# A graph network in four layers: the third and fourth layer's edges in one pass, with 30 dense blocks between the passes

## The chip, the cores and the metric

One core of a Trainium2 chip runs the whole program; everything is float32. The metric is device time in microseconds (us) of one execution, input rows in HBM to output rows in HBM. The engines are TensorE (PE), VectorE (DVE), ScalarE (ACT), GpSimd (POOL) and SyncE (SP); here POOL does nothing but issue indirect DMAs, and SP issues all plain ones.

## The reference

Four graph layers over 100,000 nodes of 64 features and 25,000 edges `(src, dst)`, sorted by `dst`. After each layer, `x = layernorm(x + layer(x))`.

```
layer 0: msg = mlp([x[src], x[dst], edge_attr]); agg = segment_sum(msg, dst); out = mlp([x, agg])
layer 1: out = segment_sum(x[src], dst) @ W.T + b
layer 2: s1, s2 = sums of x and x*x over a node's features, plus those of all its sources
         n = (deg + 1) * 64; mean = s1 / n; std = sqrt(clip((s2 - n*mean*mean) / (n - 1), 0))
         nodes without an edge: mean = 0, std = 0; out = gamma * (x - mean) / (std + 1e-5) + beta
layer 3: msg = relu([x[dst], x[src] - x[dst]] @ W_edge + b_edge)
         out = where(finite, segment_max(msg, dst), 0) + x @ W_res + b_res
```

## The kernel before

The work has two streams.

**Dense blocks.** 100 blocks of 1,000 rows go through all four layers as if no node had an edge, and their result is stored to `out`. One call of `dense_step` moves five blocks by one stage each: `dense0` (load, transposes, first products of layer 0), `dense0_out`, `dense1`, `dense2`, `dense3`. Each stage ends in `norm`: square on ACT, reduction on DVE, root on ACT, reciprocal and product on DVE.

**Edges.** The 25,000 edges are 200 tiles of 125, taken in 25 steps (`STEPS`) of two chunks `c = 0, 1` of four tiles each (500 edges). Each layer is a pass over all edges. For each edge a pass computes the new row of the edge's target (right at the last edge of a target's run) and the row of its source as a node without edges, and stores both side by side in a table `edge_rows`. POOL gathers source rows from the table of the layer before (`sources`, by index `source_all`). A running scan on DVE sums or maximises along a run of equal `dst`. The last pass scatters the rows of nodes with edges into `out` (`results`), so it must come after all dense blocks are stored.

Phase 0 does layer 0 of the edges and one dense block per step; POOL issues 24 indirect DMAs per step (16 gathers of `x`, 8 scatters to `slot_table`). Phase 1 does layer 1 and two dense blocks per step, POOL 8 gathers from `slot_table` (`slots`) and 8 of source rows. Phase 2 does layer 2 and one dense block per step, POOL 8 gathers. Phase 3 has only layer 3, POOL 8 gathers and 8 scatters per step. Between passes all rows of a table must have landed.

On every engine the order is written out: `in_turn` runs a list of chains round by round, one piece (up to a `yield`) of each chain per round, and `order` (PE, DVE) and `act_order` (ACT) give the order of the chains. An engine waits in its order; what stands behind a waiting instruction waits too. POOL and SP have their own straight lists. `again` keeps a single buffer from being written before its last reader is done.

Of the kernel before, what the change touches and what calls it, by code (L numbers as in the profile page):

```python
# [16 lines left out]
def build_gnn(nc, x, src, dst, edge_attr, mW1, mb1, mW2, mb2, uW1, ub1, uW2, ub2,  # L17
# [5 lines left out]
    f32 = mybir.dt.float32  # L23
# [8 lines left out]
    P = 125  # L32
# [13 lines left out]
    N_PLAIN = 11  # L46
    STAT_STEPS = (6, 7)
# [4 lines left out]
    tables = [nc.dram_tensor(f"edge_rows_{l}", (E, D2), f32, kind="Internal").ap() for l in range(3)]  # L52
# [9 lines left out]
    with ctx:  # L62
# [10 lines left out]
        ones2 = sb("ones2", [128, 2])  # L73
# [13 lines left out]
        w_xi = sb("w_xi", [128, D])  # L87
# [11 lines left out]
        minus_one = sb("minus_one", [P, N // P])  # L99
# [7 lines left out]
        src_f = sb("src_f", [HALF, 2, P])  # L107
        near_f = sb("near_f", [HALF, 2, P])
        last_f = sb("last_f", [HALF, 2, P])
        same_f = sb("same_f", [HALF, 2, P])  # L110
        forget_f = sb("forget_f", [HALF, 2, P])
# [21 lines left out]
        inv_n = sb("inv_n", [P, NT])  # L133
        inv_n1 = sb("inv_n1", [P, NT])


        disorder = sb("disorder", [HALF, 2, P])
# [5 lines left out]
        sort_dst = sb("sort_dst", [P, SW])  # L143
        sort_pos = sb("sort_pos", [P, SW])
        sort_cmp = sb("sort_cmp", [P, SW])
# [6 lines left out]
        sort_count = sb("sort_count", [P, 2048])  # L152
# [30 lines left out]
        e_hidS = two("e_hidS", [128, CE])  # L183
# [4 lines left out]
        e_own = two("e_own", [P, CT, D])  # L188
        new_all, e_new = wide("e_new", [2 * CT, D])
# [3 lines left out]
        e_stat = sb("e_stat", [P, 8, 2, CT])  # L193
# [13 lines left out]
        copied = sem("copied")  # L207
        falls = sem("falls")
# [48 lines left out]
        for l, y in enumerate(L):  # L257
            y.n0 = l * STEPS
            y.r0 = STEPS if l == 3 else 0
            y.s0 = (l - 1) * STEPS  # L260
# [9 lines left out]
        src_sq = pair("src_sq"); own_sq = pair("own_sq")  # L270
        sums = pair("sums"); stat = pair("stat"); raw_std = sem("raw_std"); var_ok = sem("var_ok")
        scaled = pair("scaled"); scaled_tr = pair("scaled_tr"); scaled_T = pair("scaled_T")
        srcT3 = pair("srcT3"); vz = pair("vz"); z_in = pair("z_in"); z_relu = pair("z_relu")
# [3 lines left out]
        def in_turn(*chains):  # L277

            live = list(chains)
            while live:  # L280
                for chain in list(live):
                    if next(chain, "end") == "end":
# [4 lines left out]
        base = {0: 1, 1: STEPS + 2, 2: 3 * STEPS + 3}  # L287


        order = {0: (1, 4, 3, 2, "edges", 0), 1: (1, 4, 3, "edges", 2, 0), 2: ("edges", 1, 4, 3, 2, 0),  # L290
                 3: ("edges", 4), "alone": (1, 4, 3, 2, 0)}


        act_order = {0: (4, 3, 1, 2, "edges", 0), 1: (4, 3, 1, "edges", 2, 0), 2: ("edges", 4, 3, 1, 2, 0),
                     3: ("edges", 4), "alone": (4, 3, 1, 2, 0)}

        def phases(eng, order, dense, layers, resolve=None):

            def dense_step(phase, n, edges=()):

                chains = []
                for k in order[phase]:
                    if k == "edges":
                        chains.extend(edges)
                    elif not isinstance(n, int) or 0 <= n - k < BLOCKS:
                        chains.append(dense[k](n - k))
                in_turn(*chains)

            def run(l, peeled, last=0):

                def step(t):
                    if l == 1:
                        if resolve is not None and not (isinstance(t, int) and t == STEPS - 1):
                            resolve(t + 1)
                        for c in range(2):
                            dense_step(1, base[1] + 2 * t + c, [layers[1](t, c)])
                        return
                    edges = [layers[l](t, c) for c in range(2)]
                    if l < 3:
                        dense_step(l, base[l] + t, edges)  # L320
                    elif isinstance(t, int):
                        dense_step(3, base[2] + STEPS + t, edges)
                    else:
                        in_turn(*edges)

                for t in range(peeled):
                    step(t)
                with eng.Fori(peeled, STEPS - last) as t:
                    step(t)
                for t in range(STEPS - last, STEPS):  # L330
                    step(t)

            dense_step("alone", 0)
            run(0, 3)
            if resolve is not None:
                resolve(0)
            dense_step("alone", base[1] - 1)
            run(1, 1, last=1)
            dense_step("alone", base[2] - 1)
            run(2, 1, last=3)  # L340
            run(3, 1)

# [32 lines left out]
        def step_cols(a, t):  # L375
            return a[:, bass.ds(t * (2 * CT), 2 * CT)].rearrange("p (c q) -> p c q", c=2)

        @block.sync
        def _(sp):
# [16 lines left out]
            sp.dma_start(attr_sorted.rearrange("(k m) d -> k (m d)", k=200), edge_attr.rearrange("(k m) d -> k (m d)", k=200)).then_inc(copied, 16)  # L396
            sp.wait_ge(k_zero, 2)
            col = lambda a: a.rearrange("(p o) -> p o", o=1)
            for n, (o, i) in enumerate((
                (w_raw[:, 0, :], uW2), (w_raw[0:D, 1, :], W1),  # L400
                (w_raw[0:D, 2, :], W_res), (w_raw[D:D2, 2, :], W_res),
                (w_xi[0:D, :], W_edge[0:D, :]), (w_xj[0:D, :], W_edge[D:D2, :]),
                (col_gamma[0:D, :], col(gamma)), (col_gamma[D:D2, :], col(gamma)),
                (bias_raw[:, 0, :], ub2.partition_broadcast(128)), (bias_raw[:, 1, :], b1.partition_broadcast(128)),
                (bias_raw[:, 2, :], beta.partition_broadcast(128)), (bias_raw[:, 3, :], b_res.partition_broadcast(128)),
                (w_upd_top[0:D, :], uW1[0:D, :]), (w_upd_bot[D:D2, :], uW1[0:D, :]),
                (w_upd_agg[0:D, :], uW1[D:D2, :]),
                (w_msg_x[0:D, :], mW1[D:D2, :]), (w_msg_x[D:D2, :], mW1[0:D, :]),
                (w_msg_e[0:DE, :], mW1[D2:D2 + DE, :]), (w_msg_2[:, :], mW2),
                (col_mb1[:, :], col(mb1)), (col_ub1[:, :], col(ub1)), (col_mb2[:, :], col(mb2)),  # L410
                (col_be[:, :], col(b_edge)),
            )):
                sp.dma_start(o, i).then_inc(ld_w if n < N_WORKED else ld_p, 16)
# [9 lines left out]
            sp.wait_ge(k_flags, 1)  # L423
            sp.dma_start(halves(same_row[0, :], 0), same_f[:, :, :]).then_inc(flags_out, 16)
            sp.dma_start(halves(forget_row[0, :], 0), forget_f[:, :, :]).then_inc(flags_out, 16)
            sp.wait_ge(flags_out, 32)

# [8 lines left out]
            def load(l, t, c):  # L436
                y = L[l]
                again(sp, scanned[c], 1, y.n0 + t)
                flags = forget_row if l == 3 else same_row
                sp.dma_start(e_mask[c][:, :], edge_cols(flags, t, c)[0, :].partition_broadcast(128)).then_inc(flag[c], 16)  # L440
                if l == 0:
                    again(sp, tr[c], 1, t)
                    rows_dma(sp, e_attr[c], edge_rows(attr_sorted, t, c), attr[c])
                else:
                    if l == 1:
                        again(sp, biased[c], 1, y.n0 + t)
                    elif l == 2:
                        again(sp, scaled_tr[c], 1, t)
                    else:
                        again(sp, tr[c], 1, y.n0 + t)  # L450
# [761 lines left out]
```

## Time and profile before

| | us |
|---|---|
| median of 3 runs | 2666.13 (2664.71 to 2671.44) |
| profiled execution, its own time | 2667.81 |
| its span, first to last instruction | 2666.1 |
| busy PE / DVE / ACT / POOL | 1898.2 / 1719.8 / 1048.4 / 1594.8 |

The profile is of one execution. Busy shares are means over four phases with different limits, so they are read phase by phase. "Idle before" a group is the time its engine stood still just ahead of it, with what ended that.

### The profile page before, as it was taken

Reading aid. Unit: us, or ns where it says so; the run is one execution under the profiler, and the core shown is the slowest. Engines: PE = TensorE matmul, PEld = TensorE weight load, DVE = VectorE, ACT = ScalarE, POOL = GpSimd, SP = SyncE. Lnnn points to the kernel's source line nnn. Section 1 sums busy time; section 2 is a strip of 40 time slices with the busy share of each in tenths; the row PEclk is TensorE's granted clock in tenths of the full one; section 3 lists DMA queues with packets and bytes.
Section 4 is the critical chain, followed back from the end, with each engine's and each line's share of the span. In section 5 each row is a group of like instructions: output and inputs, shape, how many; then the busy total and the mean of one; then the engine's idle time right before and its main releaser. Section 6 shows DMA issues by size and latency. Waiting matters only on the chain.

```text
span 2666.1 us, 38897 instructions
## 1 busy us (share of the span) xinstructions
PE 1898.2 (71%) x11017; PEld 1440.8 (54%) x11017; DVE 1719.8 (65%) x3383; ACT 1048.4 (39%) x2227; POOL 1594.8 (60%) x1641
## 2 busy tenths in 40 slices
PE   2788888888888777778778666667676555555564
PEld 1456555556656666666666565656565533333332
DVE  4345544554545899999999778787778833343333
ACT  0344444444444555555555434333434311111111
POOL 4777777777775766666663332323232267777776
PEclk9999999989989999999999777777777777777777
DMA  3443333233232444444444333333333232222221
GB/s 100 60 63 66 67 67 67 67 75 71 67 66 61 113 113 126 113 120 127 113 122 116 79 101 84 91 86 88 85 89 88 77 83 67 69 78 77 71 70 51
DMA packets 300279, 226.26 MB, mean 85 GB/s; under 512 B 79957, under 2 KB 258040, under 8 KB 300152
## 3 DMA queue, kind: packets, MB, share of 16 engines
q1 hardware_dynamic: 249036, 187.54, 26.0%
q0 software_dynamic: 51200, 38.27, 8.0%
q8 instruction: 13, 0.21, 0.0%
q14 instruction: 30, 0.25, 0.0%
HBM read 155.73 MB, written 74.66 MB: 86 GB/s over the span
## 4 chain that ended last, share of the span: by engine, by line
POOL 35%; DVE 25%; issue 22%; PE 11%; ACT 4%; DVEq 1%; DMA 1%; SPq 1%; POOLq 0%; ACTq 0%
POOL e_rows L615 15%; POOL slot_table L619 8%; PE bank L723 8%; POOL out_dram L619 7%; DVE d_var L1023 5%; POOL e_src L615 5%; DVE d_x L1029 4%; DVE d_u L1038 4%; DVE d_u L1053 2%; DVE e_var L1023 2%; PE bank L790 2%; ACT d_sq L847 1%; DVE e_u L1078 1%; DVE d_inv L1026 1%; ACT d_rowsT L859 1%
## 5 line engine op out<-in xcount | busy, mean ns | idle before, releaser
L615 POOL DMA_INDIRECT e_src<-edge_rows,source_all x600 | 585.4, 976 | 628.8 <-PE bank L790 385.8
L615 POOL DMA_INDIRECT e_rows<-in_x_dram,index_all x400 | 397.7, 994 | 155.2 <-issue 121.6
L790 PE MATMUL bank<-ident,e_src 125*64 125x125 f32 (+1 forms) x600 | 128.1, 366 | 260.3 <-DMA e_src<-edge_rows,source_all 165.0
L847 ACT ACTIVATE d_sq<-d_u 125x512 f32<-125x512 f32 x400 | 246.2, 630 | 170.7 <-DVE d_u L1038 106.8
L1029 DVE TENSOR_TENSOR d_x<-d_u,d_inv 125x512 f32<-125x512 f32 x400 | 276.8, 692 | 13.7
L859 ACT ACTIVATE d_rowsT<-bank 128x500 f32<-128x500 f32 x300 | 164.6, 582 | 304.8 <-PE bank L714 304.8
L615 POOL DMA_INDIRECT slot_wide<-slot_table,index_all x200 | 191.2, 956 | 145.8 <-DVE source_all L1185 88.5
L1023 DVE TENSOR_REDUCE d_var<-d_sq 125x8 f32<-125x512 f32 x400 | 262.5, 677 | 2.3 <-ACT d_sq L847 0.6
L714 PE MATMUL bank<-ident,e_rows 125*128 125x125 f32 x600 | 122.7, 349 | 187.0 <-DMA e_rows<-in_x_dram,index_all 83.1
L1038 DVE TENSOR_TENSOR d_u<-bank,bias 125x512 f32<-125x512 f32 x300 | 199.0, 684 | 86.1 <-PE bank L723 82.4
L1106 DVE TENSOR_TENSOR_SCAN e_agg<-e_mask,e_agg,bank 64x500 f32<-64x500 f32 (+1 forms) x150 | 187.2, 1248 | 100.5 <-PE bank L834 67.4
L619 POOL DMA_INDIRECT slot_table<-edge_all,index_all x200 | 212.9, 1064 | 60.9 <-issue 60.9
L619 POOL DMA_INDIRECT out_dram<-e_new,index_all x200 | 197.8, 989 | 73.0 <-issue 60.3
L790 PEld LDWEIGHTS bank<-ident,e_src 125*64 125x64 f32 (+1 forms) x600 | 86.6, 164 | 284.7 <-issue 281.3
L723 PE MATMUL bank<-w_out_a,d_hid 128*125 128x128 f32 x800 | 173.9, 302 | 78.7 <-ACT d_hid L866 78.7
L1085 DVE TENSOR_TENSOR e_u<-bank,bias 125x512 f32<-125x512 f32 (+1 forms) x100 | 55.8, 558 | 253.0 <-PE bank L723 253.0
L847 ACT ACTIVATE e_sq<-e_u 125x512 f32<-125x512 f32 (+1 forms) x200 | 114.5, 572 | 241.1 <-DVE e_u L1085 154.7
L714 PEld LDWEIGHTS bank<-ident,e_rows 125*128 125x128 f32 x600 | 91.0, 183 | 217.0 <-DVE e_rows L1160 103.5
L723 PEld LDWEIGHTS bank<-w_out_a,d_hid 128*125 128x125 f32 x800 | 135.4, 212 | 121.5 <-ACT d_hid L866 121.5
L892 ACT ACTIVATE e_rowsT<-bank 128x500 f32<-128x500 f32 x100 | 57.3, 582 | 283.7 <-PE bank L790 202.8
L723 PE MATMUL bank<-w_out_b,d_hid 128*125 128x128 f32 x800 | 165.9, 292 | 0.0
L723 PE MATMUL bank<-center,d_rowsT 128*125 128x128 f32 x800 | 165.0, 291 | 0.0
(191 smaller groups left out, 4410.9 us busy)
## 6 DMA issues: line engine op xcount, KB each, us to landing
e_mask<-same_row SPq DMA_DIRECT2D x150, 250.0 KB
edge_rows<-e_new SPq DMA_DIRECT2D x150, 224.0 KB
e_rows<-edge_rows SPq DMA_DIRECT2D x150, 224.0 KB
d_rows<-in_x_dram SPq DMA_DIRECT2D x100, 224.0 KB
out_dram<-d_x SPq DMA_DIRECT2D x100, 224.0 KB
e_mask<-forget_row SPq DMA_DIRECT2D x50, 250.0 KB
e_src<-edge_rows,source_all POOLq DMA_INDIRECT x600
e_rows<-in_x_dram,index_all POOLq DMA_INDIRECT x400
```

The lines of the kernel that those rows point to most:

```text
L615: pool.indirect_dma_start(out=o, out_offset=None, in_=table, in_offset=bass.IndirectOffsetOnAxis(ap=idx_col, axis=0)).then_inc(s, 16)
L619: pool.indirect_dma_start(out=table, out_offset=bass.IndirectOffsetOnAxis(ap=idx_col, axis=0), in_=i, in_offset=None, bounds_check=N - 1, ...
L714: last = pe.transpose(o[:, q * P:(q + 1) * P], rows(q), ident[0:P, 0:P])
L723: last = pe.matmul(o[0:P, q * width:(q + 1) * width], a[:, q * P:(q + 1) * P], w, start=k == 0, stop=k == len(terms) - 1)
L790: last = pe.transpose(b1[0:width, q * P:(q + 1) * P], e_src[c][:, q, 0:width], ident[0:P, 0:P])
L847: act.activation(o_sq, u, ACT.Square).then_inc(squared, 1)
L859: act.activation(d_rowsT[l][:, :], b[:, 0:CE], ACT.Copy).then_inc(d_ev[l], 1)
L892: act.activation(e_rowsT[c][:, :], e_bank[c][0][:, 0:CE], ACT.Copy).then_inc(rowsT[c], 1)
L1023: dve.tensor_reduce(o_var, i_sq, AX.X, ALU.add).then_inc(summed, 1)
L1029: dve.tensor_tensor(o_new, u, o_inv.unsqueeze(2).to_broadcast([P, width, D]), ALU.mult).then_inc(normed, 1)
L1038: dve.tensor_tensor(d_u[l][:, :, :], b[0:P, :].rearrange("p (r d) -> p r d", d=D), bias[l][0:P, :, :], ALU.add).then_inc(d_us[l], 1)
L1106: dve.tensor_tensor_scan(o[0:rows, :], e_mask[c][0:rows, :], i, before[0:rows, CE - 1:CE], op0, op1).then_inc(scanned[c], 1)
```

## The change

Phases 2 and 3 become one pass. In layer 1, `e_next` carries, beside each new row, its sum of squares (column 64), and `edge_rows_1` has rows of 65 numbers. After phase 1, `nodes` gathers the source row of every edge once, all 200 tiles, into a resident tile `node_all`; POOL has no buffer to wait for there. While it does, 30 dense blocks (`ALONE`) run with no edge work; to have these left, phase 1 takes two blocks per step only in its first 10 steps (`TWICE`), then one. In the last of the 30, `spread` computes layer 2's `1 / (std + eps)` for all edges at once from row sums that a layernorm fixes (mean 0), by a scan over all edges, and stores the pairs to `spread_table`; POOL then gathers the sources' values (`spreads`, one number per edge). In the merged pass `step3(t)` runs layer 2 (`layer2`) of step `t` and layer 3 (`layer3`) of step `t-1` with no table between them; the first 8 steps also take a dense block, four more drain the dense pipeline. The finished rows are written into `node_all` in place, and all scatters stand last on POOL. In the setup, the index work and SP's index loads move ahead of the weights.

```diff
-            for t in range(STEPS):
-                sources(2, t)
-            for c in range(2):
-                pool.wait_ge(stored[c], 32 * 3 * STEPS)
-            sources(3, 0)
-            sources(3, 1)
-            pool.wait_ge(d_store, 32 * BLOCKS)
-            results(0)
-            for t in range(2, STEPS):
-                sources(3, t)
-                results(t - 1)
-            results(STEPS - 1)
+            for t in range(STEPS):
+                nodes(t)
+            pool.wait_ge(spread_out, 16)
+            for t in range(STEPS):
+                spreads(t)
+            pool.wait_ge(d_store, 32 * BLOCKS)
+            for t in range(STEPS):
+                results(t)
...
+            with eng.Fori(1, TWICE) as t:
+                step1(t, 2)
+            with eng.Fori(TWICE, STEPS - 1) as t:
+                step1(t, 1)
+            step1(STEPS - 1, 1)
+            with eng.Fori(0, ALONE - 1) as t:
+                dense_step("alone", base[2] + t)
+            dense_step("alone", base[2] + ALONE - 1, [spread()])
+            step3(0, last=False)
+            with eng.Fori(1, FULL) as t:
+                step3(t)
+            for t in range(FULL, DRAINED):
+                step3(t)
+            with eng.Fori(DRAINED, STEPS) as t:
+                step3(t, blocks=0)
+            step3(STEPS, mix=False, blocks=0)
...
+            def step3(t, mix=True, last=True, blocks=1):
+                edges = [layers[3](t - 1, c) for c in range(2)] if last else []
+                edges += [layers[2](t, c) for c in range(2)] if mix else []
...
             def layer2(t, c):
+                dve.wait_ge(got_spread[c], 16 * CT * t + 16 * CT)
+                dve.wait_ge(own_rows[c], 32 * (STEPS + t) + 32)
+                dve.tensor_tensor(e_src[c][:, :, 0:D], e_rows[c][:, :, 0:D], wide(own_spread), ALU.mult)
+                dve.tensor_tensor(e_src[c][:, :, D:D2], node_tiles(t, c), wide(src_spread), ALU.mult).then_inc(scaled[c], 1)
+                yield
+                dve.wait_ge(mix_out[c], t + 1)
+                dve.tensor_tensor(both[:, :, 0:D], out_rows[:, :, 0:D], e_rows[c][:, :, 0:D], ALU.add)
+                dve.tensor_tensor(both[:, :, D:D2], out_rows[:, :, D:D2], node_tiles(t, c), ALU.add).then_inc(mixed[c], 1)
+                yield
...
             def layer3(t, c):
+                pe.wait_ge(mix_new[c], t + 1)
+                pair_transposes(b1, lambda q: e_new[c][:, 2 * q:2 * q + 2, :].rearrange("p r d -> p (r d)"), tr[c])
+                yield
+                pe.wait_ge(rowsT[c], y.r0 + t + 1)
+                pe.matmul(b1[:, 0:CE], w_pair[:, :], e_rowsT[c][:, :], start=True, stop=True).then_inc(vz[c], 1)
+                yield
+                pe.wait_ge(z_relu[c], t + 1)
+                products(b1, D, ((e_rowsT[c], w_l3[:, 0:D]), (e_hid[c], center2[:, 0:D])), prod[c])
```

On POOL, behind phase 1, before (`e_src` takes source rows, `out_dram` is `out`; the last two rows go on in turn to the end):

```order
L615 DMA e_src<-edge_rows,source_all 128x64 x232
L619 DMA out_dram<-e_new,index_all 100000x64 x8
L615 DMA e_src<-edge_rows,source_all 128x64 x8
L619 DMA out_dram<-e_new,index_all 100000x64 x8
L615 DMA e_src<-edge_rows,source_all 128x64 x8
```

and of the change:

```order
L680 DMA e_src<-edge_rows,source_all 128x64 x8
L680 DMA slot_wide<-slot_table,index_all 128x1 x8
L680 DMA e_src<-edge_rows,source_all 128x64 x16
L680 DMA node_all<-edge_rows,source_all 128x65 x200
L680 DMA src_spread<-spread_table,source_all 128x1 x200
L684 DMA out_dram<-node_all,index_all 100000x64 x200
```

The gathers of layers 2 and 3 became one of rows and one of single numbers, and every scatter moved behind them.

On PE, the head of a step of the merged pass with a dense block (`e_new` is layer 3's input, `e_src` layer 2's, `d_x` and `d_rows` the dense blocks'), of the change:

```order
L782 MATMUL bank<-ident,e_new 128x125 x8
L782 MATMUL bank<-ident,e_src 128x125 x8
L791 MATMUL bank<-w_out_a,d_hid 125x128
L791 MATMUL bank<-w_out_b,d_hid 125x128
L791 MATMUL bank<-center,d_rowsT 125x128
```

The dense block's output products now stand behind both transposes of the edges, and those of `e_src` wait for DVE's scaling at the head of the step.

## Rows read from the trace of the kernel before

**Rows 1.** The page: busy time, share of the span, instructions.

```profile
PE 1898.2 (71%) x11017; PEld 1440.8 (54%) x11017; DVE 1719.8 (65%) x3383; ACT 1048.4 (39%) x2227; POOL 1594.8 (60%) x1641
```

**Rows 2.** Stretches of four phases; behind the engines: granted clock, DMA share, GB/s.

```profile
44.19:837.27 793.08, 654.17 (x3471) 455.80 (x3472) 387.73 (x667) 333.93 (x643) 610.61 (x600) 0.93 0.34 68
900.00:1450.00 550.00, 434.70 (x3157) 358.79 (x3157) 532.87 (x1024) 317.65 (x695) 354.15 (x365) 1.00 0.43 119
1500.00:2100.00 600.00, 402.00 (x2354) 357.84 (x2352) 476.40 (x1061) 234.11 (x550) 178.43 (x184) 0.74 0.33 88
2200.00:2600.00 400.00, 234.68 (x1084) 141.30 (x1084) 148.98 (x269) 75.94 (x154) 304.64 (x314) 0.75 0.27 72
```

**Rows 3.** Groups of instructions on POOL, whole span.

```profile
L615 POOL DMA_INDIRECT e_src<-edge_rows,source_all x600 | 585.4, 976 | 628.8 <-PE bank L790 385.8 <-issue 176.7 <-DMA edge_rows<-e_new 66.4
L619 POOL DMA_INDIRECT out_dram<-e_new,index_all x200 | 197.8, 989 | 73.0 <-issue 60.3 <-DMA out_dram<-d_x 7.5 <-DVE e_new L1029 5.2
L615 POOL DMA_INDIRECT slot_wide<-slot_table,index_all x200 | 191.2, 956 | 145.8 <-DVE source_all L1185 88.5 <-issue 53.9 <-DMA slot_table<-edge_all,index_all 3.4
```

**Rows 4.** Timeline of the setup: start, duration, instruction.

```profile
23.08 0.22 DVE L955 TENSOR_REDUCE row_mean<-w_raw 128x1 f32<-128x64 f32 x1 [11.71 <-DMA bias_raw<-in_L_gnn_b_res_dram]
37.45 0.29 DVE L984 CAST dst_f<-dst_i 100x250 f32<-100x250 int32 x1
44.19 1.13 POOL L615 DMA_INDIRECT e_rows<-in_x_dram,index_all  x1 [33.64 <-DVEq L995]
66.57 0.59 PE L714 MATMUL bank<-ident,e_rows 125*128 125x125 f32 x4
```

**Rows 5.** Timeline of DVE: first and last scan of layer 1, of 50.

```profile
881.97 1.25 DVE L1106 TENSOR_TENSOR_SCAN e_agg<-e_mask,e_agg,bank 64x500 f32<-64x500 f32 x1 [3.58 <-PE bank L790]
1462.72 1.25 DVE L1106 TENSOR_TENSOR_SCAN e_agg<-e_mask,e_agg,bank 64x500 f32<-64x500 f32 x1 [0.15 <-PE bank L790]
```

**Rows 6.** Timeline of a `dense_step` alone (and, first, of output products).

```profile
869.25 0.48 PE L723 MATMUL bank<-w_out_a,d_hid 128*125 128x128 f32 x2 [1.33 <-ACT d_hid L866]
871.75 0.38 PE L723 MATMUL bank<-center,d_rowsT 128*125 128x128 f32 x2
...
1472.83 1.07 PE L714 MATMUL bank<-ident,d_x 125*128 125x125 f32 x8 [0.74 <-DVE d_x L1029]
1475.57 0.59 ACT L859 ACTIVATE d_rowsT<-bank 128x500 f32<-128x500 f32 x1
1478.19 1.24 ACT L866 ACTIVATE d_hid<-bank,col_ub 128x500 f32<-128x500 f32 x2
1481.97 0.69 DVE L1029 TENSOR_TENSOR d_x<-d_u,d_inv 125x512 f32<-125x512 f32 x1
```

**Rows 7.** Groups on DVE: its costliest of the dense blocks, and a wide reciprocal.

```profile
L1029 DVE TENSOR_TENSOR d_x<-d_u,d_inv 125x512 f32<-125x512 f32 x400 | 276.8, 692 | 13.7
L1016 DVE RECIPROCAL inv_n<-inv_n 125x200 f32<-125x200 f32 x1 | 1.4, 1403 | 0.0
```

**Rows 8.** Groups on POOL from 900 to 1450, then from 2200 to 2600.

```profile
L615 POOL DMA_INDIRECT e_src<-edge_rows,source_all x189 | 188.3, 996 | 68.0 <-issue 57.0 <-PE bank L790 11.0
...
L615 POOL DMA_INDIRECT e_src<-edge_rows,source_all x156 | 149.2, 957 | 47.5 <-issue 47.5
```

**Rows 9.** Timeline of PE in phase 2, behind a wait, and of the end.

```profile
1723.18 1.90 PE L790 MATMUL bank<-ident,e_src 125*128 125x125 f32 x8 [3.30 <-ACT e_src L915]
1724.87 0.64 PE L723 MATMUL bank<-w_out_a,d_hid 128*125 128x128 f32 x2
...
2649.27 1.00 POOL L619 DMA_INDIRECT out_dram<-e_new,index_all  x1 [5.17 <-DVE e_new L1029]
2658.29 0.98 POOL L619 DMA_INDIRECT out_dram<-e_new,index_all  x1 [0.31 <-issue]
```

**Rows 10.** Groups on DVE, by shape, 2130 to 2666.

```profile
L1106 DVE TENSOR_TENSOR_SCAN e_agg<-e_mask,e_agg,bank 64x500 f32<-64x500 f32 x50 | 62.1, 1241 | 67.4 <-PE bank L834 67.4
L1085 DVE TENSOR_TENSOR e_u<-bank,bias 125x256 f32<-125x256 f32 x50 | 21.2, 425 | 59.5 <-PE bank L723 59.5
```

## What the change will do to the time

> **What bounds the kernel now.** I read the page first, then the stretches by phase, since no engine is busy over the whole span: DVE 65%, PE 71%, POOL 60% [rows 1]. The stretches show four different limits [rows 2].
>
> Phase 0: POOL issues its 600 indirect DMAs in 793 us, 1.32 each, without ever waiting for a buffer; it is the bound. Phase 1: DVE is busy 532.87 of 550 us. The first and last scans of layer 1 are 49 intervals apart, 580.75 us, so 11.85 per chunk with its dense block, 23.7 per step [rows 5]. Phase 2: nobody is full (DVE 79%, PE 67%, POOL 30%), POOL waits for PE 385.8 us over the run [rows 3]; the limit is the chain from engine to engine within a step, and TensorE is granted 0.74 of its clock. Phase 3: POOL is busy 304.64 of 400 us, and with some 0.30 us that stand idle before every issue it is full: 16 issues take a little over 20 us. Phases 2 and 3 together run from about 1483 to the end, 1183 us.
>
> **Setup.** The index casts of DVE start at 37.45, behind 14.4 us of weight work that began at 23.08, and POOL's first gather at 44.19 [rows 4]. In the change the casts wait only for index loads issued from about 12; I count landing at 18, 2.2 us of casts, 3 of transposes and copies: first gather near 24.5. But PE is not ready sooner by as much: the weights are now loaded behind the index rows, DVE starts them near 29.5, and PE's first edge transposes come at about 64.4 in place of 66.57 [rows 4]. POOL fills both buffers in 24 issues, 31 us, at 55.5, and then waits for these transposes until 65. So of 19.7 us some 10 stay. Bounds: 2 (PE's own gain) and 19.7. **Term: −10.**
>
> **Phase 1.** Ten steps stay at 23.7. Fifteen lose one dense block; then DVE's step would be 23.7 − 8.4 = 15.3 and POOL's 16 issues bind: 8 at 0.956 + 0.30, 8 at 0.976 + 0.30 [rows 3], 20.3 us. The wait that could stretch this is DVE's for the second chunk's gather, with 12 us of work behind it and some 4 us to spare before POOL needs the next `resolve`; at TensorE's lower clock this is used up (bound 22.5). I take 21.0: 15 × (23.7 − 21.0) = 40.5. **Term: −40.5.**
>
> **Thirty blocks alone.** The trace has such a step. From its transposes of `d_x` at 1472.83 the last stage of the loop, `d_hid`, ends at 1479.43 (through `d_rowsT` at 1475.57 and two 500-column products); the output products then take 3.1 (869.25 to 872.1 and the first's wait), and only then come the next transposes: 9.9 us. DVE is done at 1482.66, inside that [rows 6]. So a block alone is bound by PE and ACT in turn, not by DVE's 8.4 (four products `d_x` of 692 ns and their companions [rows 7]). 30 × 9.9 = 297, a new stretch. In it POOL's 200 gathers into `node_all`, 200 × 1.28 = 256, are hidden. Bounds: 8.4 and 11.85, the price with a chunk beside it. One such block was there before, so **term: +287**. The first transposes of this stretch come at 1472.8 − 50.5 = 1422, those of the last block at 1709.
>
> **The scan of spreads.** It interleaves with the last block. On DVE: reciprocals of 200, 200 and 250 columns, 1.40 + 1.40 + 1.75 [rows 7], some 14 smaller operations, about 7; six hand-overs to PE or ACT at about 1; and the block's own 8.4 between: 27 us instead of 9.9 (bounds: 9.9, all hidden; 36). Then the store, about 3; POOL's eight one-number gathers, 10.0, and their landing, 2. The slots' gathers are the same operation [rows 3]. The first step of the merged pass has its second scaling at 1709 + 42 = 1751, and about 22 behind it: 1774. **Here the bulk of the cover is gone:** in these 42 us POOL does little and DVE little.
>
> **The merged pass.** DVE's work for a step: 8 operations of 256 columns at 0.425, two scans of 1.24 [rows 10], two additions of 0.67, two full norms 3.1, two half norms 2.9: 13.2; with a dense block 21.6. Now its waits, in written order. After the scalings (1.7) DVE wants the block's output products, but on PE these stand behind four sets of transposes, the last of which wait for the scalings: DVE stands 3.3. It runs on to the additions for layer 3, whose products on PE stand behind 16 products of layer 2, 8 of dense blocks and two of 500 columns: about 4. That is 29 at full clock. PE has then stood 8 to 10 us; behind a wait of 3.30 the trace shows 4.7 us at twice the duration (0.64 against 0.38 per pair) [rows 6, 9]. 2.5 for that: 31.5 (bounds 26, what phase 2 takes for less work, and 35). Four draining steps: 29, 24.5, 21.5, 20, sum 95. Steps without a block: 13.2 of work, PE's products between, 16.7 at full clock, 18.5 with the same surcharge (bounds 16 and 21). POOL's 8 issues take 10.1 per step and are never late.
>
> Sum: 1774 + 7 × 31.5 + 95 = 2089.5; dense rows landed, 2092. Then 13 × 18.5 = 240.5 and layer 3's last half step, 9: 2339; from the first of the last eight scatters to the end 17 (2649.27 to 2666.1 [rows 9]): 2356. Against that POOL: 200 scatters from 2092 at 0.989 + 0.30 [rows 3], 258, and 6.8 from the last issue to the end [rows 9]: 2357. The two ends meet; for that I add 3. Span 2360. The profiled execution took 1.7 more than its span and was 1.7 above the median, so the median I forecast is 2360 + 1.7 = 2361.7 on the profile's scale; I leave the 1.7 in, it is far below the rest: **2362**.
>
> As differences: 2666 − 10 − 40.5 + 287 + 32 (spreads, beyond the last block's 9.9) and 609 in place of 1183 for what follows. The gain is that two passes of 47 us per step become one of 18.5 to 31.5, with POOL's scatters beside the second half. POOL's count is the same before and after: 1600 issues. Nothing is saved there.
>
> **A rule against it.** POOL's issues keep their pace beside a busy DVE: 996 ns where DVE is at 97%, 957 where it is at 37% [rows 2, 8]. By the row, scatters beside the merged pass cost at most 0.04 more each, 8 us in 200. The Trainium skill, GPSIMD Engine Reference, section Key points, says that GpSimd shares its SBUF interfaces with VectorE and that instructions of VectorE with two SBUF inputs contend with it; by that rule the added scalings and products, which have two, would hold the scatters up. As a mechanism of this kernel: were POOL held for DVE's whole two-input time, some 3.5 of each 10.3 us, 200 scatters would take 346, and the end would be 2445. That is a rival below.
>
> **Rivals.**
> - *POOL alone sets the end* (23%): full steps 27.5, blocks alone 9.4, phase 1 at 20.3: 2357 − 28 − 12 − 15 − 10.5 = 2291. For it: phase 2's step of 26.2 already contains much of this chain. Against: PE's order above.
> - *PE at the lower clock more of the time* (25%): 22.5 in phase 1, full steps 34.5, empty ones 21: 22 + 21 + 12 + 32 more, 2446. For it: 0.74 in both late phases, at PE 67% and 59% busy [rows 2]. Against: the merged step gives PE 18 to 20 us of work, more than either.
> - *DVE holds POOL up* (3%): 2445. Against: rows 8.
> - *Slower than before* (2%): PE never leaves the lower clock in the merged pass. Its 18 us of work per full step double, its 11 per empty one too, and since it stands in the chain the steps become 49 and 31 or so: 8 × 17.5 + 4 × 15 + 13 × 12.5 = 362 more, 2724. It decides from 304 us, or 12 per step. Against: no stretch of the trace is near 0.5.
> - *No change* (1%): the two layers' chains do not interleave and the step costs some 12 more, at that very point.
>
> **Numbers.** Likeliest 46%, 2330 to 2390. The range takes in the first two rivals, 2285 to 2446. Under 0.3% (8 us) this kernel cannot be told from unchanged: faster 0.97, same 0.01, slower 0.02.
>
> **What would show it.** First gather near 24.5 with one wait of about 10 for PE behind 24 issues; phase 1 steps of 23.7, then 21 with POOL full; 9.9 per block alone with DVE at 85%; DVE idle in front of `d_u` behind the scalings; merged steps of 31.5 and 18.5; the scatters' first issue near 2092 and no gaps until the last steps. The forecast is wrong if PE's hand-overs in the merged pass cost more than the idle time I give them, or if the block alone costs 11.85.

## The result, and the profile after

The changed kernel takes 2548.61 us, median of 4 (2548.07 to 2554.87), beside 2668.78 (2664.71 to 2672.34) for the kernel before: a ratio of 0.9554, interval 0.9542 to 0.9567. So it is faster, but by 120 us where I had forecast some 304, and the time lies 103 above the top of the range. The profiled span is 2553.2.

The page's line of busy time, which answers to [rows 1], and its line of the granted clock in 40 slices:

```profile
PE 1934.2 (76%) x10529; PEld 1483.8 (58%) x10529; DVE 1535.7 (60%) x2999; ACT 1027.5 (40%) x2103; POOL 1621.2 (63%) x1639
...
PEclk9999999999999899988888999997777666555555
```

PE executes fewer instructions than before and is busy longer, and its clock sinks towards the end to a level below any stretch of [rows 2]. The stretches, as in [rows 2] (phase 0, phase 1 with two blocks, with one, blocks alone, merged steps with a dense block, steps without):

```profile
24.72:820.00 795.28, 647.65 (x3445) 450.77 (x3446) 397.36 (x710) 330.73 (x637) 605.77 (x594) 0.93 0.34 67
900.00:1100.00 200.00, 157.19 (x1138) 129.22 (x1137) 194.22 (x388) 115.24 (x252) 130.94 (x136) 1.00 0.47 119
1120.00:1405.00 285.00, 169.19 (x1066) 144.90 (x1064) 203.21 (x402) 108.52 (x232) 215.55 (x210) 0.82 0.45 109
1425.00:1700.00 275.00, 225.13 (x1545) 178.33 (x1546) 227.84 (x449) 168.64 (x363) 202.93 (x200) 1.00 0.32 78
1790.00:2070.00 280.00, 213.51 (x1057) 174.34 (x1055) 153.89 (x314) 97.38 (x202) 159.59 (x163) 0.71 0.15 34
2200.00:2500.00 300.00, 250.47 (x925) 191.79 (x924) 133.27 (x286) 77.69 (x154) 156.98 (x158) 0.56 0.17 43
```

Up to 1700 nothing is out of place. In the last stretch PE is busy 83% at 0.56 of its clock while DVE (44%) and POOL (52%) are half idle: PE bounds the empty steps at the end, which the sum of my forecast did not have: it had POOL and the hand-overs there.

Up to the merged pass the places are those of the forecast. Timelines of the setup (POOL's first gather, and the 25th behind its wait), of layer 1's last scan, of blocks alone, and of the second scaling of the first merged step:

```profile
24.72 1.13 POOL L680 DMA_INDIRECT e_rows<-in_x_dram,index_all  x1 [14.54 <-DVEq L1041]
64.32 0.99 POOL L680 DMA_INDIRECT e_rows<-in_x_dram,index_all  x1 [9.15 <-PE bank L835]
...
1414.08 1.25 DVE L1185 TENSOR_TENSOR_SCAN e_agg<-e_mask,e_agg,bank 64x500 f32<-64x500 f32 x1 [4.17 <-DMA e_mask<-same_row]
...
1425.46 1.07 PE L782 MATMUL bank<-ident,d_x 125*128 125x125 f32 x8 [0.60 <-DVE d_x L1100]
1693.30 1.07 PE L782 MATMUL bank<-ident,d_x 125*128 125x125 f32 x8 [0.42 <-DVE d_x L1100]
1703.19 1.07 PE L782 MATMUL bank<-ident,d_x 125*128 125x125 f32 x8 [0.42 <-DVE d_x L1100]
...
1753.64 0.42 DVE L1215 TENSOR_TENSOR e_src<-node_all,src_spread 125x256 f32<-125x256 f32 x1
```

The forecast had 24.5, a wait of 10, 1412 (1462.7 less 50.5), 1422, 9.9 per block, and 1751. From there on it comes apart. POOL's groups, which answer to [rows 3]:

```profile
L680 POOL DMA_INDIRECT node_all<-edge_rows,source_all x200 | 202.9, 1015 | 96.6 <-issue 63.7 <-DMA edge_rows<-e_hidS 33.0
L684 POOL DMA_INDIRECT out_dram<-node_all,index_all x200 | 199.9, 999 | 345.4 <-DMA out_dram<-d_x 170.6 <-DVE node_all L1100 115.1 <-issue 59.8
```

POOL waits 170.6 for the last dense rows, and in the end another 115.1 for finished edge rows: the computing is late, not the issuing.

Where PE's time goes is seen in its timeline of one step without a block. L791 is the line of `products`. The depth of a product is the number of rows (partitions) that it sums over: `1*125 1x128` is a product with one row of depth, `ones_row` times the bias of layer 2, `128*125 128x128` one of 128 rows. Each product is two records (`x2`):

```profile
2302.56 1.93 PE L782 MATMUL bank<-ident,e_new 125*128 125x125 f32 x8 [3.27 <-DVE e_new L1100]
2307.45 3.55 PE L884 MATMUL bank<-e_rowsT,w_pair 128*128 128x500 f32 x4
2311.32 0.48 PE L791 MATMUL bank<-bias,ones_row 1*125 1x128 f32 x2
2311.73 0.48 PE L791 MATMUL bank<-w_gamma,e_srcT 128*125 128x128 f32 x2
2312.14 0.48 PE L791 MATMUL bank<-bias,ones_row 1*125 1x128 f32 x2
...
2314.60 0.79 PE L791 MATMUL bank<-bias,ones_row 1*125 1x128 f32 x2
2315.32 0.79 PE L791 MATMUL bank<-w_gamma,e_srcT 128*125 128x128 f32 x2
...
2320.93 0.63 PE L791 MATMUL bank<-center,e_hid 128*125 128x64 f32 x2
```

Two things stand in these starts. One-row and 128-row products in turn follow each other by 0.41 at full clock, where 128-row products alone go every 0.22 (0.38 long, as in [rows 6]; the starts stand below, in the 128-row kernel). At the lower clock they follow each other by 0.72. And the clock, low ahead of the idle 3.27 as well as behind it, comes back at 2311, falls again at 2314.6 with no gap on PE, and stays low for the rest of the step. The last number but two is the granted clock (1.00 is 2.4 GHz, 0.50 is 1.2 GHz), the first behind the comma PE's busy time:

```profile
2290.00:2302.00 12.00, 9.29 (x40) 8.27 (x38) 3.82 (x10) 2.66 (x7) 9.26 (x10) 0.50 0.33 75
2312.50:2314.50 2.00, 2.00 (x12) 1.45 (x10) 1.17 (x3) 0.71 (x1) 1.39 (x3) 1.00 0.06 15
2315.00:2317.00 2.00, 2.00 (x7) 1.32 (x7) 0.05 (x1) 0.63 (x1) 1.39 (x3) 0.50 0.35 77
```

DVE meets it a moment later (`e_u`, of chunk 1 of the same step):

```profile
2319.73 0.42 DVE L1220 TENSOR_TENSOR e_u<-bank,e_rows 125x256 f32<-125x256 f32 x1 [4.67 <-PE bank L791]
```

### The profile page after: what moved, and what is told of

Its sections match the earlier page's. It is cut to its first block, busy times and chain, and to the rows that moved or that the text cites. A ratio compares the mean times of both kernels' runs of the same rounds, so it can differ in the third digit from the quotient of the medians.

```text
span 2553.2 us, 36090 instructions
## 1 busy us (share of the span) xinstructions
PE 1934.2 (76%) x10529; PEld 1483.8 (58%) x10529; DVE 1535.7 (60%) x2999; ACT 1027.5 (40%) x2103; POOL 1621.2 (63%) x1639
## 4 chain that ended last, share of the span: by engine, by line
POOL 32%; PE 24%; DVE 20%; issue 18%; ACT 3%; DMA 2%; DVEq 1%; SPq 0%; POOLq 0%; ACTq 0%
PE bank L791 15%; POOL e_rows L680 15%; POOL slot_table L684 8%; POOL src_spread L680 8%; DVE d_x L1100 6%; PE bank L782 5%; DVE d_var L1094 4%; PE bank L884 2%; DVE d_u L1109 2%; ACT d_sq L926 2%; DVE d_inv L1097 1%; DVE e_hidS L1094 1%; DVE e_new L1100 1%; DVE e_var L1094 1%; PE bank L860 1%
## 5 line engine op out<-in xcount | busy, mean ns | idle before, releaser
L684 POOL DMA_INDIRECT out_dram<-node_all,index_all x200 | 199.9, 999 | 345.4 <-DMA out_dram<-d_x 170.6
L1094 DVE TENSOR_REDUCE d_var<-d_sq 125x8 f32<-125x512 f32 x400 | 262.7, 677 | 37.9 <-ACT d_sq L926 36.5
L680 POOL DMA_INDIRECT node_all<-edge_rows,source_all x200 | 202.9, 1015 | 96.6 <-issue 63.7
L680 POOL DMA_INDIRECT src_spread<-spread_table,source_all x200 | 196.4, 982 | 105.0 <-issue 61.9
L680 POOL DMA_INDIRECT e_src<-edge_rows,source_all x200 | 206.8, 1034 | 60.9 <-issue 60.9
L791 PE MATMUL bank<-w_out_a,d_hid 128*125 128x128 f32 x800 | 168.7, 295 | 93.4 <-ACT d_hid L945 93.4
L791 PEld LDWEIGHTS bank<-w_out_a,d_hid 128*125 128x125 f32 x800 | 128.1, 201 | 147.2 <-ACT d_hid L945 147.2
L1185 DVE TENSOR_TENSOR_SCAN e_agg<-e_mask,e_agg,bank 64x500 f32<-64x500 f32 x100 | 124.5, 1245 | 141.1 <-PE bank L884 62.0
L926 ACT ACTIVATE e_sq<-e_u 125x512 f32<-125x512 f32 x150 | 93.5, 626 | 225.9 <-DVE e_u L1221 119.6
L791 PE MATMUL bank<-w_out_b,d_hid 128*125 128x128 f32 x800 | 161.0, 285 | 0.0
L791 PE MATMUL bank<-center,d_rowsT 128*125 128x128 f32 x800 | 160.0, 283 | 0.0
L1154 DVE TENSOR_TENSOR e_u<-bank,bias 125x512 f32<-125x512 f32 x50 | 34.6, 692 | 188.9 <-PE bank L791 188.9
L782 PE MATMUL bank<-ident,d_x 125*128 125x125 f32 x800 | 107.3, 278 | 43.7 <-DVE d_x L1100 43.7
L791 PE MATMUL bank<-w_l,d_rowsT 128*125 128x128 f32 x800 | 139.9, 331 | 0.0
L945 ACT ACTIVATE d_hid<-bank,col_ub 128x500 f32<-128x500 f32 x200 | 124.1, 670 | 35.3 <-PE bank L804 34.4
```

What stands on the lines that cost most here:

```text
L680: pool.indirect_dma_start(out=o, out_offset=None, in_=table, in_offset=bass.IndirectOffsetOnAxis(ap=idx_col, axis=0)).then_inc(s, 16)
L684: pool.indirect_dma_start(out=table, out_offset=bass.IndirectOffsetOnAxis(ap=idx_col, axis=0), in_=i, in_offset=None, bounds_check=N - 1, ...
L782: last = pe.transpose(o[:, q * P:(q + 1) * P], rows(q), ident[0:P, 0:P])
L791: last = pe.matmul(o[0:P, q * width:(q + 1) * width], a[:, q * P:(q + 1) * P], w, start=k == 0, stop=k == len(terms) - 1)
L926: act.activation(o_sq, u, ACT.Square).then_inc(squared, 1)
L945: last = act.activation(d_hid[h][:, :], d_bank[h][:, 0:CE], ACT.Relu, bias=col_ub1[:, :])
```

## The experiments

Theory A: the 8 one-row products per step cost more than their own pace, since the clock falls in them and stays low behind them; without them the kernel would take about 2385. Theory B: the clock falls because PE idles at the head of each step, and the one-row products cost only their pace; without them about 2460. Each run below is an edit of the changed kernel. The lengths of steps, given throughout, are differences between starts of DVE's first scaling in the merged steps (`e_src` from `e_rows` and `own_spread`): "full" is the mean of steps 1 to 7 (with a dense block), "draining" the sum of the next four, "empty" the mean of the twelve behind (no dense block).

| kernel | median us | full | draining | empty |
|---|---|---|---|---|
| forecast | 2362 | 31.5 | 95 | 18.5 |
| after | 2548.6 | 36.8 | 130.2 | 27.3 |
| no bias products | 2327.5 | 28.4 | 86.9 | 17.1 |
| bias 128 rows deep | 2356.5 | 30.3 | 96.6 | 18.3 |
| 112 rows | 2361.5 (one run) | 30.8 | 96.6 | 18.3 |
| 64 rows | 2429.8 (one run) | 33.8 | 107.1 | 21.3 |
| 32 rows | 2529.5 | 35.9 | 125.4 | 26.8 |
| one row, grouped | 2396.5 | 30.9 | 96.5 | 21.5 |
| one row, 512 wide | 2379.3 | 30.9 | 96.6 | 20.5 |
| after, idle filled | 2495.0 | 36.5 | 125.3 | 24.0 |
| 128 rows, idle filled | 2355.0 | 30.3 | 96.6 | 17.2 |

**Without the bias products.**

```diff
-                products(b0, D2, ((e_srcT[c], w_gamma[:, :]),
-                                  (ones_row, bias[2][0:1, 0:2, :].rearrange("o r d -> o (r d)"))), mix_out[c])
+                products(b0, D2, ((e_srcT[c], w_gamma[:, :]),), mix_out[c])
```

> Leaves out the products of ones_row with the row of layer 2's bias (its beta), 8 per step of the merged pass; nothing else is changed, so layer 2 of the edges is computed without its beta. Theory A (these products cost more than their own pace: beside them TensorE's granted clock falls to the lower level and stays there for the rest of the step): steps without a block 27.3 to about 19, full ones 36.8 to about 32, granted clock of 2200 to the end back above 0.7, time about 2385. Theory B (the clock falls because TensorE stands idle at the head of each step, and the 8 products cost only their own time, 0.41 a pair less 0.22 a product): 3 to 4 less per step, the clock in the last stretch stays near 0.56, time about 2460.

This kernel leaves out layer 2's beta on the edges, so its rows are not those of the reference; it only measures. 2327.45 (2325.48 to 2332.55), 0.8718 of before (0.8703 to 0.8732): 221 us less than the changed kernel. Theory B's 2460 is out; theory A's 2385 was too high by 58, with full steps of 28.4 where it had 32 and empty ones of 17.1 where it had 19. The clock did not come back as far as it said: 0.65 from 2200 to 2300, for 0.57 in the changed kernel and the more than 0.7 expected, with PE busy 61% there for 86%.

**The same sum, 128 rows deep.**

```diff
+            pool.memset(ones_all[:, :], 1.0)
+            pool.memset(beta_top[:, :], 0.0)
...
+            link(dve.tensor_copy(beta_top[0:1, :], bias[2][0:1, 0:2, :].rearrange("o r d -> o (r d)")))
...
-                                  (ones_row, bias[2][0:1, 0:2, :].rearrange("o r d -> o (r d)"))), mix_out[c])
+                                  (ones_all, beta_top[:, :])), mix_out[c])
```

> The same 8 bias products per step, but 128 rows deep: a tile of ones over 128 partitions, times a matrix that has the bias in row 0 and zeros below. Same number of products, same columns. If the one-row depth is what makes the pair slow and lowers the clock: 16 products at 0.22 are 3.5 per step in place of 6.6, and the clock is back, time about 2405. If it is the number of products that costs: no change, 2549.

2356.45 (2353.48 to 2359.13), 0.8817 (0.8802 to 0.8832): 192 less with as many products and columns as before, and 128 times the multiplications (the added rows of `beta_top` are zeros). The expectation had 2405, 49 too high. Number and columns cost 29 us, against the run without these products; the rest is a matter of depth. PE in an empty step, and the stretch of such steps:

```profile
2196.63 0.38 PE L795 MATMUL bank<-w_gamma,e_srcT 128*125 128x128 f32 x2
2196.85 0.38 PE L795 MATMUL bank<-beta_top,ones_all 128*125 128x128 f32 x2
2197.06 0.38 PE L795 MATMUL bank<-w_gamma,e_srcT 128*125 128x128 f32 x2
```

```profile
2230.00:2330.00 100.00, 77.22 (x448) 63.07 (x446) 63.41 (x132) 36.25 (x72) 76.08 (x75) 0.76 0.22 58
```

Starts 0.22 apart, and the clock at 0.76. POOL has no wait left but the one for the dense rows, so the end is its own:

```profile
L688 POOL DMA_INDIRECT out_dram<-node_all,index_all x200 | 203.8, 1019 | 147.3 <-DMA out_dram<-d_x 85.3 <-issue 62.0
```

**One row, but not in turn**: four one-row products of a chunk, then the four with `w_gamma`.

```diff
-                products(b0, D2, ((e_srcT[c], w_gamma[:, :]),
-                                  (ones_row, bias[2][0:1, 0:2, :].rearrange("o r d -> o (r d)"))), mix_out[c])
+                row = bias[2][0:1, 0:2, :].rearrange("o r d -> o (r d)")
+                for k, (a, w) in enumerate(((ones_row, row), (e_srcT[c], w_gamma[:, :]))):
+                    for q in range(CT):
+                        last = pe.matmul(b0[0:P, q * D2:(q + 1) * D2], a[:, q * P:(q + 1) * P], w, start=k == 0 and q == 0, stop=k == 1 and q == CT - 1)
+                last.then_inc(mix_out[c], 1)
```

> The same one-row products, but not in turn with the 128-row ones: the four of a chunk first, then the four with w_gamma. If the switch between one-row and 128-row products is what costs: as with the 128-row bias, about 2405 to 2430. If the one-row product itself is slow, or lowers the clock by itself: within 0.5% of 2549.

2396.49 (2394.76 to 2397.17), 0.8969 (0.8954 to 0.8984): 152 of the 192 us are back, a little more than expected. It is mostly the alternation that costs. PE in an empty step:

```profile
2261.10 1.13 PE L877 MATMUL bank<-bias,ones_row 1*125 1x128 f32 x8
2262.16 1.14 PE L877 MATMUL bank<-w_gamma,e_srcT 128*125 128x128 f32 x8
2263.23 1.13 PE L877 MATMUL bank<-bias,ones_row 1*125 1x128 f32 x8
2264.29 1.89 PE L877 MATMUL bank<-w_gamma,e_srcT 128*125 128x128 f32 x8
2266.71 0.62 PE L791 MATMUL bank<-w_l,e_rowsT 128*125 128x64 f32 x2
```

Four one-row products take 1.06, as long as four of 128 rows. By 0.22 each that would be 0.88, so 0.18 is left for the one change of depth in each group; in turn it is 0.41 - 0.22 = 0.19 each. Both readings agree: **at full clock each change between one row and 128 rows costs 0.18 to 0.19 us, the depth itself nothing.** Still the clock falls here too, within the last group, and most empty steps take 23.3 where some take 18.4.

**One one-row product of 512 columns per chunk.**

```diff
-                products(b0, D2, ((e_srcT[c], w_gamma[:, :]),
-                                  (ones_row, bias[2][0:1, 0:2, :].rearrange("o r d -> o (r d)"))), mix_out[c])
+                pe.matmul(b0[0:P, :], ones_row[0:1, 0:P], bias[2][0:1, :, :].rearrange("o r d -> o (r d)"), start=True, stop=False)
+                for q in range(CT):
+                    last = pe.matmul(b0[0:P, q * D2:(q + 1) * D2], e_srcT[c][:, q * P:(q + 1) * P], w_gamma[:, :], start=False, stop=q == CT - 1)
+                last.then_inc(mix_out[c], 1)
```

> The bias of a chunk comes from one one-row product of 512 columns in place of four of 128, then the four with w_gamma add onto it: 2 one-row products per step in place of 8, the same number of one-row columns. If the one-row columns lower the clock: about 2500. If the switching between the two kinds costs: about 2420.

2379.27 (2375.13 to 2383.21), 0.89 (0.8886 to 0.8915), neither number that was expected, and 17 less than grouped. That is not the pace: at full clock the groups take 1.05 and 1.06 here too. The clock is higher, 0.69 from 2230 to 2330 where the grouped kernel has 0.62.

**PE's idle time filled**, in the changed kernel and in the 128-row one.

```diff
...
+            def fill():
+                yield
+                yield
+                pe.wait_ge(d_us[0], BLOCKS)
+                for k in range(4):
+                    pe.matmul(bank[0][:, 0:CE], w_upd_top[:, :], d_rowsT[0][:, :], start=True, stop=True)
...
-                    in_turn(*edges)
+                    in_turn(*edges, *([fill()] if fill is not None else []))
```

> The changed kernel as it is, with four idle products of 500 columns and 128 rows put on TensorE at the end of each step without a block, into a bank that nobody reads any more, where TensorE otherwise waits 3.3 for e_new. 3.4 at full clock. If TensorE's idle time at the head of a step is what lowers its clock (theory B): granted clock from 2250 on up from 0.56 to 0.8, steps without a block from 27.3 to about 21, time about 2480. If the one-row products do it (theory A, so far 2356 against 2549 without them): the clock still falls within them, steps stay within 1 of 27.3, time 2535 to 2570.

> The same four idle products per step without a block, in the kernel whose bias products are 128 rows deep. What is left of the lower clock there (0.76 from 2230 to 2330, steps of 18.1) is by my forecast the surcharge of idle time, 1.8 per step: then the clock goes to 0.9 or more and the steps to about 17. If idle time has no part in it, the steps get longer by up to 3, since the idle products stand ahead of e_new's transposes. The end is set by POOL, so the whole stays within 0.5% of 2356 either way; the steps decide.

2494.99 (2493.72 to 2503.12), 0.9353 (0.9332 to 0.9374), and 2355.01 (2353.53 to 2361.42), 0.8828 (0.8811 to 0.8845). The first number lies between the two, nearer to theory B's 2480 than to theory A's 2535; the steps (24.0 for 21 or 27) are in the middle. The head of the step is at full clock now, and the fall within the alternation stays:

```profile
2251.73 1.02 PE L782 MATMUL bank<-ident,e_new 125*128 125x125 f32 x8
2255.90 0.48 PE L791 MATMUL bank<-w_gamma,e_srcT 128*125 128x128 f32 x2
...
2261.25 0.78 PE L791 MATMUL bank<-bias,ones_row 1*125 1x128 f32 x2
2262.43 0.63 PE L791 MATMUL bank<-center,e_hid 128*125 128x64 f32 x2
```

So idle time has a share, 54 us of the 192: without it empty steps are 3.3 shorter here, and 1.1 in the 128-row kernel (18.3 to 17.2). But it is not what theory B says, that the clock falls because of it. The clock falls in the alternation with PE busy, with the filler and without it; with the filler it is back at the head of the step (2251.73, 1.02 for the eight transposes), without it only in the products (2302.56, 1.93). The idle time delays the return.

**Other depths**: `ones_all[0:32, :]` and `beta_top[0:32, :]`, likewise 64 and 112.

> The bias products 32 rows deep in place of 1 or of 128, everything else as in the 128-row version. If any depth other than that of the products beside it costs the switch: about 2530 to 2560, as with one row. If only the share of rows in use counts for the clock, and the pace is as with one row: between, about 2450. If only a single row is slow: 2356.

> The bias products 64 rows deep. If every depth that is not that of its neighbours costs the switch: as with 32 rows, products every 0.41 at full clock, 2530. If half the rows is near enough: 2356.

> The bias products 112 rows deep beside 128-row ones. If the switch costs at any other depth: 0.41 and 2530. If a depth in the last quarter counts as full, as the 125-row transposes beside 128-row products seem to: 0.22 and 2356.

32 rows: 2529.54 (2527.09 to 2533.6), 0.948 (0.9464 to 0.9496), at the edge of the 2530 to 2560 of any depth that differs. 64 rows: 2429.84, and 112 rows: 2361.46, one run each. The surprise is 64, which I had expected like 32 or like 128. PE and the stretch of empty steps there:

```profile
2237.06 0.48 PE L795 MATMUL bank<-w_gamma,e_srcT 128*125 128x128 f32 x2
2237.47 0.48 PE L795 MATMUL bank<-beta_top,ones_all 64*125 64x128 f32 x2
```

```profile
2150.00:2300.00 150.00, 118.30 (x599) 88.88 (x599) 86.87 (x185) 49.62 (x99) 114.35 (x114) 0.83 0.22 56
```

The pace is the slow one, the clock is high. It does fall in this kernel, but elsewhere: at 2225.7, with PE idle ahead of its wait of 3.27 for `e_new`, and not in the alternation:

```profile
2223.00:2225.00 2.00, 0.52 (x5) 0.38 (x4) 1.44 (x3) 0.72 (x2) 1.70 (x2) 1.00 0.39 150
2226.00:2228.00 2.00, 1.21 (x6) 1.16 (x7) 1.79 (x5) 0.24 (x2) 1.70 (x2) 0.50 0.05 15
```

It is the same throughout the empty steps. The one-row kernel has 11 falls of the clock from 2180 to 2480 and the 32-row kernel 11 from 2170 to 2460, every one with PE busy. The 64-row kernel has 10 from 2150 to 2360 and the 128-row kernel 10 from 2130 to 2300, every one in PE's idle time or within 1 us behind it. The same stretch with 32 rows:

```profile
2150.00:2300.00 150.00, 126.62 (x487) 97.92 (x487) 67.78 (x143) 39.58 (x77) 112.72 (x113) 0.59 0.20 49
```

This splits the excess in two, as far as one run of the 64-row kernel can: the **changes of depth** cost 2429.8 - 2356.5 = 73 us (25 steps of 16 changes at 0.19 would be 76), the **clock** 2548.6 - 2429.8 = 119, with the 54 of the idle time in it. POOL sets the end of the 128-row kernel and the computing that of the other two. By the computing alone the parts are 75 and 120: the last step with layer 2 starts at 2300.5, 2376.0 and 2496.0.

**More blocks beside layer 1**: with the 128-row bias and alone.

```diff
-    TWICE = 10
+    TWICE = 16
```

> The 128-row bias, and TWICE from 10 to 16: six more dense blocks beside the chunks of layer 1, six fewer in the merged pass (2 full steps in place of 8). Phase 1 +19 (6 steps of about 23.7 for 20.5), merged pass -6 x (30.4 - 18.1) = -74: dense rows landed near 2029 in place of 2084. POOL, which waited 85 for them, is through with the spreads at 2019, waits 10, and needs 264 for its 200 scatters and 8 to the end: about 2301. If the scatters are not what sets the end there, but the computing: 2356 + 19 - 74 = 2301 as well or less. If DVE in phase 1 becomes slower than before with the blocks: 2330.

> TWICE from 10 to 16 in the changed kernel as it is, with the one-row bias products left. +19 in phase 1 and -6 x (36.8 - 27.3) = -57 in the merged pass: about 2511. The computing still sets the end, POOL waits for DVE in the last steps. If the two mendings are worth the same apart and together (2356 - 2288 = 68): 2481.

2288.28 (2287.31 to 2292.4), 0.8576 (0.8562 to 0.859), the fastest version, 13 below the 2301 expected, and 2502.5 (2492.52 to 2506.44), 0.9373 (0.935 to 0.9396), 9 below the 2511 expected. Moving the six blocks is worth 46 us where the computing sets the end and 68 where POOL waited for dense rows. In the first POOL no longer waits for dense rows, its 200 scatters follow the spreads at once:

```profile
L688 POOL DMA_INDIRECT out_dram<-node_all,index_all x200 | 203.8, 1019 | 63.1 <-issue 62.0 <-DVE node_all L1104 1.1
```

**Dense output products first** on PE in the merged pass.

```diff
-        order = {0: (1, 4, 3, 2, "edges", 0), 1: (1, 4, 3, "edges", 2, 0), 3: ("edges", 1, 4, 3, 2, 0),
+        order = {0: (1, 4, 3, 2, "edges", 0), 1: (1, 4, 3, "edges", 2, 0), 3: (1, "edges", 4, 3, 2, 0),
```

> The 128-row bias, and on TensorE the dense output products of the merged pass ahead of the edges' transposes in place of behind them (order[3] begins with 1). If, as the prediction had it, DVE stands after its scalings because these products are queued behind four sets of transposes (5.7 per full step in the 128-row run), DVE finds them done: full steps from 30.5 to about 26 to 27, dense rows landed some 35 earlier, near 2049; then the whole 2356 - 35 = 2321. If the wait only moves to the next hand-over (the scan's products then come later by the 2.7 to 4.7 of the dense ones): full steps within 1.5 of 30.5, time 2345 to 2356.

2330.44 (2324.59 to 2335.59), 0.8724 (0.8697 to 0.8751); full steps 27.3 for 30.3, 26 us in all where 35 were expected. In the 128-row kernel DVE stood before `d_u`, behind its scalings:

```profile
1869.52 0.69 DVE L1113 TENSOR_TENSOR d_u<-bank,bias 125x512 f32<-125x512 f32 x1 [5.73 <-PE bank L795]
```

With the new order that wait is gone; a wait of 3.62 for ACT's `d_sq` stands in its place, which is why 3 of 5.7 come back. The queue on PE that the forecast named is shown.

## Why the prediction was wrong

By its steps, with what was measured:

- **Setup**, -10: layer 1's first scan came at 874.47 for 881.97 [rows 5], -7.5. First gather and POOL's wait as forecast.
- **Phase 1**, 21.0 per step with one block: 21.1 as a mean of 14 (scans at 1113.07 and 1408.67), single steps from 19.1 to 23.3; the last scan came 1.9 after its forecast place. Right.
- **Blocks alone**, 9.9: 9.9. Right; it was read from one block in the trace [rows 6], which had all the parts.
- **Spreads**, 27 and 1751: the second scaling of the first merged step at 1753.6. Right.
- **Merged pass**, 609 us from there: **the step that failed.** The words are "whose products on PE stand behind 16 products of layer 2". 16 is the right count, but eight of them are one row deep, and I gave all of them the price of the 128-row products in the trace. The bounds of 26 to 35 and 16 to 21 did not contain it, since they were drawn around idle time and order, not around that price. No row of before shows products of two depths in turn; the term had neither a row nor a bound of its own. Its size: 73 us of pace, 119 of clock.
- With that one thing taken out the rest of the sum holds. The 128-row kernel, with products of layer 2 of one depth only, has full steps of 30.3 (31.5 forecast), draining ones of 96.6 in sum (95), empty ones of 18.3 (18.5), first scatter at 2083.6 (2092), and ends at 2356.5 (2362). Within it two small terms cancel: the dense rows land 8 earlier, and the scatters take 1.33 for 1.29 each, 8 more in 200. The price of "16 products of layer 2" is thus the term that was mis-sized, and the clock that falls in them is what my surcharge for idle time did not cover.
- **The idle time**, a surcharge of 1.8 per empty step: 1.1 in the 128-row kernel. The row behind it was read too narrowly. There the starts of pairs are twice as far apart (0.43 for 0.22), not the durations (0.64 for 0.38), and the clock was low ahead of that wait too: 0.50 from 1716 to 1720. The wait did not begin the low stretch.
- **DVE's waits** in a full step, in the 128-row kernel: behind the scalings 5.7 for 3.3; the next, "about 4", was 0.9, with 1.5 and 1.3 more before layer 3's sums. Together 9.4, where the forecast had 7.3 and the surcharge of 2.5, 9.8: the total came right, and its split did not, which is luck.
- **The rivals.** "PE at the lower clock more of the time" had the right engine and a small part of the cause: it laid the low clock to waits, whose share is 54 us, and reached 2446 (its terms add to 87, and 2362 and 87 are 2449; nothing hangs on that). "PE never leaves the lower clock" went too far (steps of 49 and 31); it was turned down because "no stretch of the trace is near 0.5", which holds only for the instruction mix of that trace. "DVE holds POOL up" did not happen: scatters of 999 to 1019 ns for 989 [rows 3], 6 us at most. The Trainium skill, GPSIMD Engine Reference, section Key points, says that VectorE's instructions with two SBUF inputs contend with GpSimd at the SBUF interfaces. My mechanism for it would have cost 88 us more; by these rows, any such contention is within 30 ns of a scatter.
- A page could have warned me. The Trainium skill, TensorEngine Tiling (Array Packing), section Key Properties, says that changing the tiling mode drains TensorE. The Trainium skill, TensorEngine Tiling (Array Packing), section Available Configurations, lists modes of 32, 64 and 128 rows. The runs agree as far as they go: 1, 32 and 64 rows beside 128 pay 0.19 per change, 112 rows beside 128 start 0.22 apart, and among one-row products nothing is paid. That a product of few rows enters another mode by itself is my reading, and that a drain is what takes the 0.19 no row shows; depths between 64 and 112 were not run.

What stays open: why the clock falls with PE busy at 1 and 32 rows and only at PE's idle time at 64 rows, in products of the same pace. The runs show that it does, and that filling the idle time does not prevent it; they don't show what the chip measures. Nor was the clock's part of the wide version taken apart.

## What to carry to other kernels

Price a matmul by the depth of its neighbours, not by its shape alone: a one-row product for a bias is cheap only at the rate of its changes of depth. Pad it with zeros to full depth (2356 us here for 2549), or put products of one depth together (2396). And where a change puts an instruction in a place where the trace shows none of its kind, give that instruction its own bound, however small it looks: all the care in the rest of a sum does not make up for it.

## What the runs showed of the hardware

- A change of depth between 128-row and 1-, 32- or 64-row float32 products: 0.19 us each at full clock. 112 beside 128: none.
- Products 1 or 32 rows deep in turn with 128-row ones: the granted clock fell from 2.4 to 1.2 GHz with no gap on PE, in 22 of 22 falls, 0.56 to 0.59 over the stretch. 64 rows in the same places: 0.83, 128 rows: 0.76 to 0.78, and all 20 falls at PE's idle time or right behind it. Doing 128 times the multiplications, the added ones with zeros, made the kernel 192 us faster.
- A one-row product by itself is no slower than one of 128 rows: 1.06 for four of either.
